# Six shifts in the order of issue of TensorE, ScalarE and VectorE in a fused attention and expert kernel

## The edit

On TensorE, `values(7)` of the last sequence moves ahead of the transposes `X1T` of the expert sum `acc`. On ScalarE, `copy_o(0)` moves from the head of step 4 to the end of step 3, ahead of `exps(6)`; the token copy `copy_hi("YT")` moves from the head of step 6 to the end of step 5, ahead of `exps(8)`; `route_tanh(0)` moves behind `gate_act(1)`. On VectorE, the two products that scale the keys (`normalise_k`) move behind the second `score_min` of step 9; the last four steps of the inverse norms stay where they were. No operation is added or taken away. In the prologue `normalise_k` is only split in two calls.

```diff
--- before.py
+++ after.py
@@ -643,6 +643,8 @@
                     if isinstance(b, int) and b == 1 and h == 6:
 
                         pe.wait_ge(lo_split, PIECES)
+                    if moe and h == 0:
+                        values(PAIRS - 1, m)
                     if tail:
                         if h == 0:
 
@@ -656,8 +658,6 @@
                     if tail:
                         if h in (1, 2, 3):
                             gate_up(X0 + h - 1, m1)
-                    if moe and h == 0:
-                        values(PAIRS - 1, m)
                     if moe and 6 < h < 6 + X0:
                         gate_up(h - 6, m)
                     if att and (b, h) != (0, 0):
@@ -883,16 +883,10 @@
                         copy_q(2, b, b, has)
                     if moe and h == 1:
                         copy_o(PAIRS - 1, m, has)
-                    if att and h == 4:
-                        copy_o(0, b, has)
                     if pre and h == 1:
                         copy_x(b, has)
                     if pre and h == 12:
                         copy_k(b, has)
-                    if moe and h == 6:
-                        copy_hi("YT", col("g_out"), m)
-                    if moe and h == 7:
-                        route_tanh(0, m)
                     if tail:
                         if h == 0:
                             copy_hi("X1T", 1.0, m1)
@@ -909,6 +903,8 @@
                             gate_act(X0 + h - 1, m1)
                     if moe and 6 < h < 6 + X0:
                         gate_act(h - 6, m)
+                    if moe and h == 7:
+                        route_tanh(0, m)
                     if att and (b, h) != (0, 0):
                         copy_pt(h, b)
                     if att and h in PAIRS_AT:
@@ -935,6 +931,10 @@
                         copy_o(h // 2 - 1, b, has)
                     if att and h in (6, 14):
                         copy_sums(h // 8, b, has)
+                    if att and h == 3:
+                        copy_o(0, b, has)
+                    if moe and h == 5:
+                        copy_hi("YT", col("g_out"), m)
                     ahead = h + LEAD
                     if att and ahead < HEADS:
                         exps(ahead, b)
@@ -1209,9 +1209,11 @@
                 pre_steps.link(V.tensor_scalar(ss[:], ss[:], 1e-24, None, ALU.max))
                 rsqrt_begin(pre_steps, rn[:], ss[:], rn_tmp[:])
 
-            def normalise_k(b):
+            def inverse_norms_end():
                 rsqrt_end(pre_steps, rn[:], ss[:], rn_tmp[:])
                 pre_steps.end()
+
+            def normalise_k():
                 for t in range(T):
 
                     at = T * HEADS + t
@@ -1427,7 +1429,7 @@
                             sum_squares(4, b)
                             inverse_norms(b)
                         if h == 9:
-                            normalise_k(b)
+                            inverse_norms_end()
                     if moe and h == 6:
                         route_begin(0, m)
                         gate_up(0, m)
@@ -1436,6 +1438,8 @@
                         score_min(ahead + 1, b)
                     if ahead % 2 == 0 and pre and ahead >= HEADS:
                         score_min(ahead + 1 - HEADS, b + 1)
+                    if pre and h == 9:
+                        normalise_k()
                     if tail:
                         if h == 10:
                             last_stats(m1)
@@ -1549,7 +1553,8 @@
             sum_squares(3, -1)
             sum_squares(4, -1)
             inverse_norms(-1)
-            normalise_k(-1)
+            inverse_norms_end()
+            normalise_k()
             dve.wait_ge(ld_krows, 16)
             null = krow("null_bias")
             V.scalar_tensor_tensor(out=bias_all[:, :, S], in0=null, scalar=-2.0, in1=null, op0=ALU.mult, op1=ALU.add)
```

## The program it belongs to

```python
q = l2norm(xn @ Wq) * q_scale          # 16 heads of 64
k = l2norm(xn @ Wk) * k_scale          # one head of keys and values, shared, and a null key
p = softmax(8.0 * q @ k.T + bias + mask)
y = layernorm((p @ v) @ Wout) * g_out
logits = (y @ Wr) / sqrt(128)          # route: two of 8 experts, softmax over the two
h = sum_e w[e] * ((y @ W1[e]) * silu(y @ W3[e])) @ W2[e] + shared expert
x1 = x + h
z = second expert layer of x1          # 8 experts of 64, two chosen, and a shared one
out = x1 + layernorm(z) * ln_g + ln_b
```

## Baseline

| what | value |
|---|---|
| time, median of 3 runs | 596.52 us (594.45 to 598.6) |
| profiled execution | 597.15 us, span 595.3 us |
| mean granted TensorE clock, share of full | 0.951 |
| busy, share of the span: PE, PEld, DVE, ACT, POOL | 87%, 72%, 72%, 54%, 43% |
| chain of work that ended last, by engine | PE 57%, DVE 23%, issue 10%, ACT 8%, DMA 1% |
| waits before the values' products (PE L479 for ACT's copy L806) | 9.3 us in 8 waits, longest 1.6 us |
| waits of DVE's low half of the tokens (L1232) for ACT's copy L870 | 20.9 us in 11 waits, longest 4.7 us |
| waits of ACT's routing tanh (L874) for DVE's L1273 | 18.7 us in 16 waits, longest 2.7 us |

### Its profile

How to read it: one execution, slowest core, us unless ns; L and a number is a source line. 1 busy time by engine, 2 the same in 40 slices (tenths; PEclk the granted TensorE clock), 3 DMA queues, 4 the chain that set the end, 5 groups by cost and what they waited for, 6 DMA issues and landing times.

```text
span 595.3 us, 12611 instructions
## 1 busy us (share of the span) xinstructions
PE 519.7 (87%) x4036; PEld 431.4 (72%) x4036; DVE 425.8 (72%) x1746; ACT 319.9 (54%) x1011; POOL 258.1 (43%) x348
## 2 busy tenths in 40 slices
PE   2479688899989998999899999999899879988876
PEld 1246456688877977887778777887788667877865
DVE  4978935696578866796768766985689654764864
ACT  2347675556556575566565655566555644541211
POOL 3619658443651747182835475264718200202000
PEclk9859868999999999999999998999999989999997
DMA  7261230101101021102110210102110211010000
GB/s 200 71 250 43 78 96 23 37 2 27 48 2 36 2 47 37 38 2 46 37 37 1 47 37 3 36 3 46 37 37 1 46 37 35 2 43 4 1 10 9
DMA packets 29921, 23.71 MB, mean 40 GB/s; under 512 B 1752, under 2 KB 27928, under 8 KB 29728
## 3 DMA queue, kind: packets, MB, share of 16 engines
q1 hardware_dynamic: 29856, 22.91, 14.8%
HBM read 21.65 MB, written 1.25 MB: 38 GB/s over the span
## 4 chain that ended last, share of the span: by engine, by line
PE 57%; DVE 23%; issue 10%; ACT 8%; DMA 1%; POOL 0%; DVEq 0%; SPq 0%; ACTq 0%; POOLq 0%
PE bank_s L455 8%; PE bank_d L575 8%; PE bank_m L496 5%; PE bank_pv L479 4%; PE bank_g L430 4%; DVE prob L1126 3%; DVE hid L1296 3%; PE bank_d L604 2%; PE bank_g L432 2%; PE bank_g L431 2%; ACT act_g L863 2%; PE bank_pt L465 2%; ACT prob L844 2%; DVE acc L1319 2%; PE bank_u L430 2%
## 5 line engine op out<-in xcount | busy, mean ns | idle before, releaser
L844 ACT ACTIVATE prob<-prob,s_min 128x129 f32<-128x129 f32 (+1 forms) x256 | 114.3, 451 | 44.5 <-DVE s_min L1126 44.3
L287 POOL TENSOR_TENSOR bias_b<-bias_all,mask_row 128x257 f32<-128x257 f32 x112 | 79.3, 708 | 25.0 <-DVE mask_row L1171 25.0
L1126 DVE CUSTOM_DVE_ANT_0 prob<-bank_s,bias_b 128x129 f32<-128x129 f32 (+1 forms) x256 | 80.7, 353 | 10.8 <-issue 9.4
L853 ACT ACTIVATE probT<-bank_pt 128x384 f32<-128x384 f32 x128 | 62.2, 486 | 38.0 <-PE bank_pt L467 37.6
L575 PE MATMUL bank_d<-down,hid 128*128 128x128 f32 x576 | 77.2, 277 | 2.1 <-DVE acc L1319 1.8
L455 PE MATMUL bank_s<-kT,qT 64*128 64x129 f32 (+1 forms) x512 | 64.8, 374 | 11.8 <-DVE s_min L1126 10.8
L1020 POOL TENSOR_TENSOR oT<-oT,r_rep 128x1024 f32<-128x1024 f32 x16 | 38.2, 2388 | 83.0 <-DMA r_rep<-bias_by_distance 83.0
L575 PEld LDWEIGHTS bank_d<-down,hid 128*128 128x128 f32 x576 | 69.9, 191 | 4.2 <-DVE acc L1319 4.0
L1013 POOL TENSOR_TENSOR qn<-q_raw,rn 128x512 f32<-128x512 f32 x32 | 34.7, 1089 | 87.6 <-DVE rn L1099 87.5
L863 ACT ACTIVATE act_g<-bank_g 128x512 f32<-128x512 f32 x72 | 42.4, 589 | 56.4 <-PE bank_g L432 56.4
L1296 DVE SCALAR_TENSOR_TENSOR hid<-act_g,bank_g 128x512 f32<-128x512 f32 x72 | 49.1, 681 | 32.6 <-ACT act_g L863 31.8
(11 more groups left out here) (225 smaller groups left out, 1366.2 us busy)
## 6 DMA issues: line engine op xcount, KB each, us to landing
r_rep<-bias_by_distance SPq DMA_DIRECT2D x44, 256.0 KB, 4.0
hid<-in_split SPq DMA_DIRECT2D x9, 295.0 KB, 2.9
bias_all<-bias_by_distance SPq DMA_DIRECT2D x8, 256.0 KB, 4.9
down<-in_down SPq DMA_DIRECT2D x1, 1984.0 KB, 10.6
out<-norm SPq DMA_DIRECT2D x8, 128.0 KB, 3.9
x_sb<-in_x SPq DMA_DIRECT2D x1, 768.0 KB, 8.9
bias_b<-in_split SPq DMA_DIRECT2D x1, 584.0 KB, 6.2
oT<-in_rows SPq DMA_DIRECT2D x1, 384.0 KB, 6.8
```

Of the source, the lines that this page charges most:

```text
L287: engine.tensor_tensor(bias_b[:, h, SB1:SB1 + S + 1], bias_all[:, h, :], mask[:, SB1:SB1 + S + 1], ALU.add)
L844: i = nc.scalar.activation(p[:, at:at + w], p[:, at:at + w], ACT.Exp, scale=-1.0, bias=s_min[:, n % PROBS, t:t + 1], accum_out=s_sum[:, t, ...
L853: nc.scalar.activation(probT[:, h % 4, :], bank_pt[:, 0:3 * P], ACT.Copy).then_inc(pt_copied, 1)
L1126: i = V.tensor_tensor_reduce(out=prob[:, n % PROBS, at:at + w], in0=bank_s[h % 2][:, at:at + w], in1=bias_b[:, h, at:at + w], scale=1.0, s ...
```

## Expected

No engine is full; waits hop between TensorE (57%), VectorE (23%) and ScalarE (8%). Five terms sum to 2.6 us a turn, about 20 us over seven or eight turns, halved to 10 us: 586 us, range 577 to 594.

## Measured

Change in run time: -2.5%.

The changed kernel takes 580.88 us (median of 4 runs, 578.9 to 584.34) beside 596.4 us (594.45 to 598.6): a ratio of 0.9753, 95% interval 0.9708 to 0.9798, so 15.5 us less. The forecast was 586 us, with 577 to 594.

The account below looks back on a forecast made before the run.

Parts of the forecast that it names:

- the side that had a chance of 0.68: Whole kernel: faster by over 1%; within 1% had a chance of 0.27, slower by over 1% had 0.05.
- tanh behind the second gate: ScalarE: the second gate (0.59 us) runs while VectorE still routes, so about 0.7 us a turn leaves the chain.
- last values ahead of the transposes: TensorE: the last values fill the wait for the expert sum, 0.60 us a turn.
- token copy ahead of the exponentials: ScalarE: it brings the logits forward until TensorE's previous products end, TensorE's wait of 0.59 us a turn.
- first output copy ahead of the exponentials: ScalarE: ends TensorE's 1.22 us wait, but only the 0.3 us a turn leaving ScalarE's list count.
- key products behind the minimum: VectorE: the products, 0.20 us each, leave the stretch ahead of a score minimum, about 0.4 us a turn.
- I count half, 10 us: Whole run: part of each gain is waited out where the lists next meet, so half of about 20 us counts.
- seven or eight turns: Middle of the run: 2.6 us a turn over this many turns gives about 20 us.
- The way to the other side: ScalarE: early token copy waits for TensorE's token transposes; a microsecond in each of eight turns would give about 604 us.

## Afterwards

### Why the prediction was right

**The outcome and its cause.** The time fell by 15.5 us, to 580.88 us, inside the range (577 to 594 us) and on the side that had a chance of 0.68. The main cause is the end of four separate stalls in every full turn (turns 2 to 6 of 16 steps each, which run at full clock), each of them an engine held at the head of its list by an operation that could have stood later or earlier: with the routing tanh put back alone the turn grew from 61.83 to 62.65 us, with the last value products put back to 62.42 us, with the token copy to 62.24 us, with the first output copy to 62.12 us. These are 0.82, 0.59, 0.41 and 0.29 us, 2.11 us in all, and the turn fell by 2.12 us (63.95 to 61.83 us). With the tanh and the last values moved alone in the old kernel the turn fell by 1.38 us: two thirds of it. Over the five full turns the 2.12 us make 10.6 of the 14.5 us between the two profiled spans; the rest isn't assigned to any move.

**The terms.** The prediction gave each move a price per turn from the waits in the old profile.

| move | forecast, us a turn | measured by undoing it, us a turn |
|---|---|---|
| tanh behind the second gate | 0.7 | 0.82 |
| last values ahead of the transposes | 0.6 | 0.59 |
| token copy ahead of the exponentials | 0.6 | 0.41 |
| first output copy ahead of the exponentials | 0.3 | 0.29 |
| key products behind the minimum | 0.4 | 0.05 |
| sum | 2.6 | 2.16 |

**What held best** was to ask of each wait what would hold the engine next. TensorE had waited 1.22 us for the first output copy; the prediction counted 0.3 us, since the scores that follow need a query copy behind the same exponentials. After the change TensorE does wait 0.71 us there, and the copy is worth 0.29 us. The tanh of the routing, which stood ahead of the second expert's gate (`act_g`) in ScalarE's list, shows the opposite case. ScalarE and VectorE in the old kernel, by their timelines:

```profile
306.75 0.21 ACT L874 ACTIVATE ldiff<-ldiff 128x16 f32<-128x16 f32 x1 [1.32 <-DVE ldiff L1273]
306.87 0.58 ACT L863 ACTIVATE act_g<-bank_g 128x512 f32<-128x512 f32 x1
...
307.48 0.69 DVE L1296 SCALAR_TENSOR_TENSOR hid<-act_g,bank_g 128x512 f32<-128x512 f32 x1 [0.77 <-ACT act_g L863]
```

ScalarE stood 1.32 us before the tanh, while TensorE's last matmul into the gate's bank ended at 306.01 us. After the change the gate ends at 300.72 us, just ahead of the routing on VectorE (300.80 us), and all that VectorE had waited for that gate (0.77 us) left the turn. The Trainium skill, page "PSUM — Partial Sum Buffer", section "Engine vs sequencer instructions", calls the queues of ScalarE, VectorE and GpSimd strict FIFO; the old trace agrees, since that gate, its bank full at 306.01 us, starts only at 306.87 us, behind the tanh.

**What failed in the sum** was its last step, "I count half, 10 us", on the ground that part of each gain would be waited out at the next meeting of the lists. In full turns 2.12 of the 2.6 us was kept. Only two of the moves lost anything: the token copy 0.2 us, since TensorE's own wait was 0.34 us while the prediction took the weight load's 0.59 us (why the copy brought 0.07 us more than that wait isn't known); and the key products all but 0.05 us. The three others kept what they were priced at, so the half that was to be waited out wasn't. The sum also took seven or eight turns; five are full turns, and what the others gained can't be told from their changes of clock. Unhalved, its 20 us would have given about 577 us, the edge of the range; 2.6 us over five turns give about 583 us. That the point lay within 5 us of the measured time is in part luck, since the two counts pulled opposite ways.

**The key products were mis-sized and misread.** The prediction took 0.20 us each from the chain of waits, and a gain of 0.4 us from their leaving the place ahead of a score minimum. A row of the chain shows only the part of an operation that lies on the chain; the two products take 1.34 us in the old profile and 1.30 us in the new one. They stand in a stretch in which VectorE has hardly a gap (4.36 of 4.50 us busy in the old kernel, from 316.4 us). By VectorE's timeline of the old kernel and then of the new one, in the same step (`prob` is the score minimum, `hid` the product with the gate):

```profile
318.41 1.34 DVE L1218 TENSOR_TENSOR kn<-kv_raw,rn 128x128 f32<-128x128 f32 x2
319.68 0.28 DVE L1126 CUSTOM_DVE_ANT_0 prob<-bank_s,bias_b 128x129 f32<-128x129 f32 x1
...
320.23 0.68 DVE L1296 SCALAR_TENSOR_TENSOR hid<-act_g,bank_g 128x512 f32<-128x512 f32 x1
```

```profile
311.69 0.29 DVE L1126 CUSTOM_DVE_ANT_0 prob<-bank_s,bias_b 128x129 f32<-128x129 f32 x1
...
312.25 1.30 DVE L1220 TENSOR_TENSOR kn<-kv_raw,rn 128x128 f32<-128x128 f32 x2
313.48 0.68 DVE L1298 SCALAR_TENSOR_TENSOR hid<-act_g,bank_g 128x512 f32<-128x512 f32 x1
```

The minimum comes first now and the scores of step 11 start 0.60 us sooner behind those of step 9. But the gate's product behind both starts as late as it did, 2.05 and 2.04 us after the start of the last step of the norms, and TensorE, which needs that gate's bank, loses 0.57 us on the way to the scores of step 13. With the products put back alone the way from step 9 to 11 took 7.93 us instead of 7.34 us, that from 11 to 13 7.58 us instead of 8.14 us, and the turn was 61.88 us instead of 61.83 us.

**The way to the other side**, that the token copy would hold ScalarE until the tokens are transposed, didn't come about in the full turns: in none of the five does ScalarE wait for the transposes before the copy, and with the copy put back the turn was 0.41 us longer. In turn 1 ScalarE does wait 1.71 us there, and 0.99 us with the copy put back; that turn's way from the scores of step 5 to those of step 7 is 12.75 and 12.90 us long in these two, so no loss by it shows.

**The size of the whole gain** is 15.5 us by the medians and 14.5 us by the two profiles. Of the latter 10.6 us are five full turns of 2.12 us. Another 0.74 us is a dip of the clock in the old profile. The rest lies in the first two turns and the last three, where the length of stretches at half clock differs from run to run; which move, if any, changed those is open.

### What to carry to other kernels

Where engines work through fixed lists, price a move by the next thing that would hold the same engine, not by the wait that it ends: a wait of 1.2 us was worth 0.3 us here because another input came 0.7 us later, and one of 0.77 us was worth 0.82 us because nothing else held that engine. Operations that only exchange places within an engine that has no gap gave next to nothing here (0.05 us), though the one that now comes first gained 0.60 us. When whole times scatter by 1%, measure the period of the repeating part in the trace: it told moves of 0.05 and 0.29 us apart.

### What the runs showed of the hardware

**Key products beside GpSimd.** Each of the two key products reads two tiles in SBUF, 128x128. Their times, from the view of that tile in the old kernel (all 16, then the first product of the turn shown above) and in the new one (first and second): minimum, median and maximum in ns.

```profile
L1218 DVE TENSOR_TENSOR kn<-kv_raw,rn x16: 291/712/1133, 25.8 to 447.2; 128x128 f32<-128x128 f32 x16
...
L1218 DVE TENSOR_TENSOR kn<-kv_raw,rn x1: 292/292/292, 318.4 to 318.4; 128x128 f32<-128x128 f32 x1
```

```profile
L1220 DVE TENSOR_TENSOR kn<-kv_raw,rn x1: 654/654/654, 312.3 to 312.3; 128x128 f32<-128x128 f32 x1
...
L1220 DVE TENSOR_TENSOR kn<-kv_raw,rn x1: 727/727/727, 312.8 to 312.8; 128x128 f32<-128x128 f32 x1
```

GpSimd's timeline beside them, in the old kernel and then in the new one:

```profile
318.45 1.15 POOL L1013 TENSOR_TENSOR qn<-q_raw,rn 128x512 f32<-128x512 f32 x1 [13.98 <-DVE rn L1099]
319.56 0.69 POOL L287 TENSOR_TENSOR bias_b<-bias_all,mask_row 128x257 f32<-128x257 f32 x1
```

```profile
311.71 1.04 POOL L1013 TENSOR_TENSOR qn<-q_raw,rn 128x512 f32<-128x512 f32 x1 [12.76 <-DVE rn L1099]
312.72 0.69 POOL L287 TENSOR_TENSOR bias_b<-bias_all,mask_row 128x257 f32<-128x257 f32 x1
```

In the old kernel the first product takes 292 ns and the second 1133 ns, ending at 319.75 us, just behind GpSimd's normalising product (to 319.60 us). In the new one the first takes 654 ns and ends behind that same product, the second 727 ns and ends behind GpSimd's next one (to 313.41 us). The Trainium skill, page "SBUF — State Buffer", section "Who interferes with whom", says that a VectorE instruction with two SBUF inputs contends with a GpSimd instruction that reads SBUF; these ends agree. The pattern repeats in the other full turns (291 to 293 ns for the first product before, 648 to 654 ns after). No run here moved GpSimd's work away, so the cause was read from the timelines and not isolated. By estimate about 0.7 us of VectorE's time in a turn, the 1.3 us less two times 0.29 us, would hang on it; what the turn would gain isn't shown.

**The clock outside the full turns.** The busy times by stretches of 3 us (us, then PE, PEld, DVE, ACT and POOL busy with counts, granted clock, DMA share, GB/s), before and then after:

```profile
66.00:69.00 3.00, 1.35 (x11) 0.81 (x11) 2.77 (x13) 1.73 (x7) 2.87 (x4) 1.00 0.01 2
...
72.00:75.00 3.00, 2.47 (x12) 1.86 (x10) 2.75 (x11) 1.93 (x8) 3.00 (x3) 0.50 0.36 101
...
81.00:84.00 3.00, 3.00 (x18) 1.67 (x17) 0.02 (x1) 2.05 (x9) 1.86 (x4) 0.58 0.39 103
...
105.00:108.00 3.00, 1.23 (x6) 0.51 (x4) 3.00 (x11) 1.86 (x6) 1.57 (x4) 1.00 0.00 0
108.00:111.00 3.00, 2.81 (x26) 2.43 (x26) 0.61 (x2) 1.77 (x7) 2.85 (x5) 1.00 0.03 5
```

```profile
66.00:69.00 3.00, 1.30 (x11) 0.76 (x11) 2.76 (x15) 1.68 (x7) 2.87 (x4) 1.00 0.01 3
...
72.00:75.00 3.00, 3.00 (x15) 1.96 (x17) 3.00 (x8) 2.98 (x13) 3.00 (x3) 0.50 0.36 101
...
81.00:84.00 3.00, 2.03 (x19) 1.63 (x21) 2.69 (x8) 2.61 (x10) 2.34 (x4) 1.00 0.35 95
...
102.00:105.00 3.00, 1.55 (x6) 1.07 (x7) 2.37 (x8) 1.02 (x3) 1.97 (x3) 0.87 0.00 0
105.00:108.00 3.00, 3.00 (x18) 2.50 (x16) 0.48 (x1) 2.00 (x7) 1.42 (x4) 0.50 0.02 5
```

At 66 to 69 us TensorE stands idle for more than half of the time in both, and its clock falls from 2.4 to 1.2 GHz behind it (0.50 of full at 72 to 75 us). Before, it is still mostly low at 81 to 84 us (0.58); after, it is back. In turn 1 a stretch as idle (1.23 us busy of 3) is followed by no fall before, while in one of 1.55 us after the change the clock already falls (0.87, then 0.50): from the scores of step 5 to those of step 7 of that turn the old kernel takes 9.06 us and the new one 12.75 us. With the tanh, the last values, the key products or the token copy put back it is 12.37 to 12.91 us, so none of these four moves brings it by itself; with one profile of the kernel before, it isn't known whether that kernel mostly escapes it.

Turn 0 from step 9 on takes 22.98 us before and 23.45 us with the key products put back, 19.64 us after and 19.87 to 20.26 us with the token copy, the last values or the tanh put back. In the two long ones the clock at 81 to 84 us is still low (0.58 and 0.50), in the four short ones it is at full. The two long ones are those with the key products ahead of the minimum; with one profile of each, whether the products' place earns these microseconds once stays open.
